# The page copies of the last four batches issued from GpSimd's queue

## The edit

The loop that copied the pages in SyncE's period is gone, and at the end of each of GpSimd's periods the same pages are copied with the same function from GpSimd's queue. GpSimd waits once for the table of page numbers. The semaphores that the key loads wait for are the same.

```diff
--- before.py
+++ after.py
@@ -324,9 +324,6 @@
                     sp.wait_ge(S["xl_new"], 6 * C)
                     for b in range(B // 2, B):
                         x_store(b)
-                if j + 1 < len(PAGES_BY):
-                    for n in range(PAGES_BY[j], PAGES_BY[j + 1]):
-                        pages_of(n // NPP, n % NPP, n % NPP + 1)
                 x_load(j + 3)
                 w_load(j - 1)
                 store(j - (UNITS - B + 2))
@@ -487,6 +484,12 @@
             pool.memset(mask_u[:, :, L:KEYS], 0.0).then_inc(S["zeroed"], 1)
             normal(0)
             k_low(0)
+            def late_pages(first, last):
+                if first == B // 2 * NPP:
+                    pool.wait_ge(S["ld_table"], 16)
+                for n in range(first, last):
+                    copy_page(pool, n, page_ids, pages, kv_batch).then_inc(S[f"pages{n // NPP}"], 16)
+
             for j in range(0, PERIODS):
                 q_sum(j)
                 q_scales(j)
@@ -494,6 +497,8 @@
                 v_low(j)
                 w_low(j - 2)
                 k_low(j + 1)
+                if j + 1 < len(PAGES_BY):
+                    late_pages(PAGES_BY[j], PAGES_BY[j + 1])
 
         @block.scalar
         def _(act):
```

## The computation

```
q = rope(rmsnorm(x @ Wq)); k = rope(rmsnorm(x @ Wk)); v = x @ Wv   # 32 heads of q, 8 of k and v
kc = k_cache[block_table].reshape(B, 16 * 32, 8, 128)
vc = v_cache[block_table].reshape(B, 16 * 32, 8, 128)
k_all = concat(kc, k); v_all = concat(vc, v)       # 512 cached keys and 128 new ones
probs = softmax(mask(q @ k_all.T * SCALE))
x = x + (probs @ v_all) @ Wo
```

## Baseline

| | |
|---|---|
| time, median of 3 runs | 1283.62 us (1280.13 to 1283.71) |
| time of the profiled execution | 1282.66 us |
| its span | 1280.8 us |
| TensorE (PE) busy | 1207.0 us, 94% |
| VectorE (DVE) busy | 976.6 us, 76% |
| ScalarE (ACT) busy | 830.2 us, 65% |
| GpSimd (POOL) busy | 596.4 us, 47% |
| mean granted clock of TensorE | 0.976 |
| page copies | 128 of 256 KB, issued by SyncE, 3.3 us to landing |

### Its profile

One profiled execution on the slowest core, in us unless ns is written; L12 is line 12 of the kernel. 1 busy time (PEld: TensorE's weight loads), 2 busy tenths in 40 slices (PEclk: granted clock), 3 DMA queues, 4 the chain that ended last, 5 costly groups with the idle time before them and its releaser, 6 DMA issues.

```text
span 1280.8 us, 22255 instructions
## 1 busy us (share of the span) xinstructions
PE 1207.0 (94%) x6848; PEld 1043.3 (81%) x6848; DVE 976.6 (76%) x2003; ACT 830.2 (65%) x2251; POOL 596.4 (47%) x669
## 2 busy tenths in 40 slices
PE   6697887879999999999999999999999999999997
PEld 3575776768888888888888888888888888888885
DVE  4686255658888888888888888888888888887775
ACT  3212575557777777777777777777777777776663
POOL 3999633334444444444444444444444444443330
PEclk9888998989999999999999999999999999999998
DMA  7576487773333333333343333333333333332310
GB/s 239 181 243 181 145 232 212 203 199 103 104 103 104 103 96 94 88 87 102 104 103 104 103 98 99 92 87 89 104 103 104 104 104 98 98 87 77 91 50 25
DMA packets 209720, 151.87 MB, mean 119 GB/s; under 512 B 139834, under 2 KB 179003, under 8 KB 207555
## 3 DMA queue, kind: packets, MB, share of 16 engines
q1 hardware_dynamic: 208402, 148.08, 41.3%
q10 hardware_dynamic: 880, 1.32, 0.3%
q0 software_dynamic: 320, 1.05, 0.2%
HBM read 144.11 MB, written 39.86 MB: 144 GB/s over the span
## 4 chain that ended last, share of the span: by engine, by line
PE 79%; POOL 9%; SPq 4%; issue 3%; DMA 2%; DVE 2%; ACT 1%; ACTq 0%; DVEq 0%; POOLq 0%
PE pt L884 10%; PE po L738 6%; PE py L738 5%; PE py L740 5%; PE py L739 5%; PE sc L739 5%; PE sc L738 5%; PE sc L740 5%; PE po L740 5%; PE po L739 5%; PE pq L740 4%; PE pq L738 4%; PE pq L739 4%; POOL over L399 4%; PE pkv L740 2%
## 5 line engine op out<-in xcount | busy, mean ns | idle before, releaser
L501 ACT ACTIVATE ph<-pt 128x512 fp32r<-128x512 f32 x320 | 189.9, 594 | 119.5 <-PE py L740 85.4
L1016 DVE TENSOR_TENSOR pl<-pt,ph 128x512 fp32r<-128x512 f32 x320 | 218.4, 682 | 44.6 <-ACT ph L501 44.3
L1279 DVE SCALAR_TENSOR_TENSOR acc<-po,inv_total,acc 128x512 f32<-128x512 f32 x256 | 191.0, 746 | 8.7 <-PE po L740 6.8
L738 PE MATMUL sc<-kh,qh 128*128 128x320 f32 x512 | 163.7, 320 | 3.5 <-DVE ql L1016 2.3
L406 POOL TENSOR_SCALAR k_mean<-sums 128x1 f32<-128x1 f32 x64 | 12.2, 191 | 322.2 <-ACT squares L577 322.1
L739 PE MATMUL sc<-kl,qh 128*128 128x320 f32 x512 | 158.8, 310 | 0.0
L740 PE MATMUL sc<-kh,ql 128*128 128x320 f32 x512 | 158.3, 309 | 0.0
L1204 DVE CUSTOM_DVE_ANT_0 probs<-sc,mask_u 128x640 f32<-128x640 f32 x128 | 104.7, 818 | 61.4 <-PE sc L740 61.4
L1204 DVE CUSTOM_DVE_ANT_0 w_first<-sc,mask_u 128x640 f32<-128x640 f32 x128 | 104.7, 818 | 55.4 <-PE sc L740 55.4
L738 PE MATMUL po<-w_half,oh 128*128 128x512 f32 x256 | 114.3, 446 | 25.3 <-DVE ol L1016 22.5
L438 POOL TENSOR_TENSOR vl<-v_raw,vh 128x512 fp32r<-128x512 f32 x64 | 83.2, 1300 | 111.7 <-ACT vh L501 111.7
(11 more groups left out here) (272 smaller groups left out, 3362.5 us busy)
## 6 DMA issues: line engine op xcount, KB each, us to landing
kv_batch<-in_pages SPq DMA_DIRECT2D x128, 256.0 KB, 3.3
x_unit<-x_parts SPq DMA_DIRECT2D x62, 512.0 KB, 3.6
w_raw_u<-in_w_units SPq DMA_DIRECT2D x56, 320.0 KB, 4.2
mask_u<-mask_rows SPq DMA_DIRECT2D x64, 256.0 KB, 3.3
k_raw<-kv_batch SPq DMA_DIRECT2D x64, 256.0 KB, 5.2
v_raw<-kv_batch SPq DMA_DIRECT2D x64, 256.0 KB, 4.7
x_parts<-parts SPq DMA_DIRECT2D x6, 512.0 KB, 5.1
w_first<-in_w_units SPq DMA_DIRECT2D x1, 2560.0 KB, 10.0
```

Of the source, the lines that this page charges most:

```text
L501: return act.activation(dst, src, ACT.Copy, **kw)
L738: pe.matmul(bank, hi, mhi, start=first, stop=False)
L1016: return dve.tensor_tensor(dst, src, hi, ALU.subtract)
L1279: dve.scalar_tensor_tensor(out=acc[:, u % B, :], in0=po[:, :], scalar=inv_total[:, u % 2, h:h + 1], in1=acc[:, u % B, :], op0=ALU.mult, op ...
```

## Measured

Change in run time: +2.5%.

The changed kernel takes 1315.1 us (median of 4 runs, 1314.31 to 1316.07) against 1283.66 us before (median of 4 runs, one more than in the table of the kernel before); the ratio is 1.0246, 95% interval 1.0219 to 1.0274. Its profiled span is 1314.4 us against 1280.8 us.

A forecast was written before the change was run, and what follows sets the result against it. SyncE's queue bound the first seven attention periods; on GpSimd the copies stand in a loop through TensorE. Five periods add about 57 us, one gains 2, together some +55 us: 1338 us predicted, between 1298 and 1378.

The forecast's parts named there:

- The predicted +55 us: Whole kernel: about +57 us from five periods with twelve copies, less 2 us from the period with four.
- What bound the stretch before: Attention's first seven periods: held by SyncE's queue, not TensorE; 23.63 us with twelve copies against 16.88 us without.
- The full 20 us: Taking copies off SyncE is worth at most the first seven periods' excess over 16.88 us, about 20 us in all.
- the other side that the prediction named: GpSimd hands on a copy in well under 0.7 us, kernel ends about 1265 us; faster by over 0.3%: 0.12.
- the loop: GpSimd to TensorE and back: sum 1.3 us, 0.2 to the turn, 12.2 to the keys' end, then twelve copies.
- The time per page: A page copy on GpSimd: 0.98 us for the DMA plus 0.74 us around it, 1.7 us, an estimate.
- The clock: TensorE idles longer, so its granted clock, 0.93 in such a period before, may fall a little further; no time given.
- The periods compared: Five periods with twelve copies: 34 us each after the change against 22 to 24 us before.
- +57: Five periods with twelve copies, each 13.7 + 12 x 1.7 = 34 us against 22 to 24: about +57 us.
- The period with four copies: The attention period with four copies on GpSimd: 13.7 + 6.8 = 20.5 us, a gain of 2 us.

## Afterwards

### Why the prediction was right, and where its sizes were off

The main cause: with the change, GpSimd issues twelve page copies in a period, at 1.12 us each, between the low half of one unit's keys and the sum of the next unit's rotated q, and TensorE, which must turn (transpose) that q, waits for it. Those waits come to 49.6 us, in place of 17.4 us of waiting for a factor that late values from SyncE's full queue had held up. With the copies left on SyncE, and GpSimd held by register reads and a tiny operation at that same place, the kernel took 1322.0 us, so GpSimd's time alone brings the loss. With the same copies in GpSimd's queue, but their page numbers fixed in the program, it took 1276.8 us, so the queue alone does not. The predicted +55 us came out as +31 us: the mechanism was right, and several sizes in its sum were off, partly against each other.

**What bound the stretch before.** The prediction said that SyncE's queue held the first seven periods, that twelve copies made one 22 to 24 us long against 16.88 us, and that about 20 us were to be had. With half of the copies on each queue the kernel took 1274.2 us, 8 us below the 1282.4 us of the kernel before measured beside it, at periods of 19.8 to 21.2 us. So the pressure on SyncE was worth something. The full 20 us were reached by no run: in this kernel TensorE still waited 14.4 us for the sum of q. The same holds for the other side that the prediction named, about 1265 us if a copy took GpSimd well under 0.7 us: at 0.49 us a copy the kernel took 1276.8 us. Even then the loop over GpSimd is 13.7 + 5.9 = 19.6 us, above 16.88, and TensorE waited 14.1 us for the sum. And the first two periods were not over 16.88 us before (14.9 and 16.7 us), so nothing was to be had in them by that measure.

**The loop.** The prediction put the copies into a loop: sum of q 1.3 us, 0.2 to its turn, 12.2 us from the turn to the end of the next keys, then the copies. This is what happened: q's sum starts the moment the last copy ends, and TensorE starts the turn 0.05 us after the sum (220.62 after a sum from 219.30 to 220.57; the 0.2 us had been read from no row). The same copies placed behind the scales of q brought 1303.4 us, and moved TensorE's wait to other work.

**The time per page was mis-sized, 1.7 us against 1.12 us.** The prediction took 0.98 us for GpSimd's DMA instruction from the only two in the trace, which were indirect ones; a plain copy of 256 KB took 0.486 us, as on SyncE (0.492). The rest around it, put at 0.74 us as on SyncE, was 0.63 us. Over sixty pages in five periods that is 0.58 x 60 = 35 us too much.

**The clock was under-sized.** The prediction let the clock fall "a little further" and gave it no time. The stretch from q's turn to the end of the keys, 12.2 us at a granted clock of 1.00 in the kernel before, took longer behind each wait. First the kernel before, then three such stretches of the changed one:

```profile
293.34:305.56 12.22, 12.22 (x74) 10.73 (x73) 9.79 (x21) 9.00 (x22) 4.94 (x5) 1.00 0.18 38
```

```profile
220.60:235.60 15.00, 14.98 (x73) 12.99 (x74) 8.52 (x18) 8.55 (x20) 6.38 (x9) 0.80 0.06 22
249.60:263.80 14.20, 14.18 (x73) 12.43 (x74) 8.49 (x18) 8.55 (x20) 6.36 (x9) 0.85 0.15 46
278.10:291.80 13.70, 13.65 (x73) 12.04 (x74) 8.51 (x18) 8.55 (x20) 6.39 (x9) 0.89 0.24 55
```

The same count of matmuls, 73 against 74, takes 1.5 to 2.8 us more; TensorE is busy throughout, so this isn't waiting. That is why these periods take 27.7 to 29.0 us and not 13.7 + 12 x 1.12 = 27.1 us.

**The periods compared were not quite matched.** The copies in SyncE's queue slowed the period behind their own, those in GpSimd's slow their own, so the five periods that now hold twelve copies took 102.6 us before, not five times 22 to 24. From sum of q to sum of q:

| period | 0 | 1 | 2 | 3 | 4 | 5 | 6 | 7 | sum |
|---|---|---|---|---|---|---|---|---|---|
| before, us | 14.9 | 16.7 | 18.9 | 24.4 | 22.1 | 22.4 | 21.9 | 16.9 | 158.1 |
| after, us | 28.1 | 14.3 | 27.7 | 29.0 | 28.5 | 27.7 | 17.6 | 16.9 | 189.7 |
| copies | 12 | 4 | 12 | 12 | 12 | 12 | 0 | 0 | |

The five heavy periods went from 102.6 to 140.9 us, +38 us, where the prediction had +57. Its 34 us a period was 30 us too much in all (35 for the pages, less 5, above all for the clock). Its time for the same periods before the change was 11 us too much as well, and so hid part of the error: 57 - 30 + 11 = 38. One term was missing: the period behind the last copies gained 4.3 us, as nothing held it on SyncE any more.

**The period with four copies came out by luck.** The prediction had 20.5 us, 2 us less than before; it gained 2.4 us, but from 16.7 to 14.3 us. Both of its terms were about 6 us too long, since the loop is shorter there:

```profile
177.32 1.27 POOL L424 TENSOR_TENSOR w_first<-w_first 128x512 f32<-128x512 f32 x1
...
187.88 0.59 POOL L51 DMA_DIRECT2D kv_batch<-in_pages  x1
...
191.65 1.30 POOL L424 TENSOR_TENSOR w_first<-w_first 128x512 f32<-128x512 f32 x1
```

From the sum to the first copy it is 10.6 us, not 13.7, and the four copies take 3.8 us, not 6.8.

All together, +38.3 - 2.4 - 4.3 = +31.6 us, near the 31.4 us between the medians.

### What to carry to other kernels

Idle share is no licence: GpSimd was 47% busy, but its idle time lay ahead of work that waited for others, and where the copies were put, ahead of the sum of q, there was 1.2 us of it in a period without copies. Ask of an in-order engine what stands right behind the new instructions and who waits for that. Putting new work into several gaps, in pieces no longer than each gap, would follow from this, but was not tried. A DMA whose address is read from a table costs the issuing engine more than the DMA instruction, here 1.12 us against 0.49; when one queue is too full, splitting the issues over two did better (1274.2 us) than moving them all (1315.1 us).

### What the runs showed of the hardware

- GpSimd's plain DMA of 256 KB occupied it 0.486 us, its indirect ones 0.95 to 1.02 us; the read of a register and what belongs to it add 0.63 us that the page does not count as busy. A whole copy took GpSimd 1.12 us, SyncE 1.23 us.
- The copies from GpSimd's queue took longer to land than those from SyncE's: a median of 4.6 us in the changed kernel, 5.0 us with half of the copies on each queue and 6.7 us with fixed page numbers, against 3.3 to 3.4 us. Why was not tried; the kernels with 5.0 and 6.7 us were the fastest.
- With six copies from GpSimd's queue and six from SyncE's in a period, all DMAs of the core together moved 218 to 264 GB/s, and the kernel was 8 us faster than before. The Trainium skill, "DMA: Bandwidth & Descriptors", section "Issuing engines are not separate DMA queues", says that all issuing engines share the same 16 DMA engines and that a second one only saves issuing time. The runs agree in that the time followed the issuing: 0.49 us a copy in place of 1.12, in the same queue, took the kernel from 1315.1 to 1276.8 us.
- After TensorE had waited 9.1 us, the granted clock was 0.53 from 219.30 to 227.00 us, close to its lower level (1.2 of 2.4 GHz), and four turns of 128x128 took 1.11 us in place of 0.60. The Trainium skill, "TensorE: Matmul & The Clock Gate", section "Part 1: The HAM clock gate", tells of a gate that passes half or all of the pulses by how busy TensorE has been; the row agrees with the half.
- Two of the first twelve copies took 2.3 us each instead of 1.12, and one register read 1.467 us, while SyncE stored x in the same stretch. Why was not tried.
